# A transformer layer in three stages on eight cores: the order of loads and first work, the quantisation of weights, and who computes the late norms and roundings

## What was changed

The loads of SyncE, the programs of all engines up to step 0, and the bookkeeping of PSUM banks take a new order: the low-rank part of k and the first context come first, then Wk's first half, then q's, and v's last; the second halves follow the image weights in the order v, k, q. The low-rank q is split on VectorE instead of GpSimd, and so is the first half of Wv. There are fewer of keep_busy's matmuls at the start, behind waits of their own. The second queries of the first tile move from step 0 to step 2, where keep_busy ran. The weights are quantised in four pieces (steps 2, 3, 5, 6) instead of two (steps 1, 5), and finished on GpSimd in steps 7, 8, 10, 11 instead of 5 and 10. Three of the four late norms take 1/sqrt from one `pow` on GpSimd (variance to the power -0.5) instead of ten small VectorE instructions. In stage c GpSimd also adds the rounding constant to the first half of both tiles and takes it off again for three of four halves (two before).

```diff
@@ SyncE
-            load_lora("v")
             load_lora("k")
+            load_ctx(0)
             sp.dma_start(alpha[:], ...)
-            load_ctx(0)
             load_half(a_wk, d["Wk"], "k", 0)
             load_lora("q")
+            load_half(a_wq, rows_of(d["Wq"]), "q", 0)
+            load_lora("v")
             load_half(a_wv, d["Wv"], "v", 0)
...
             load_ipa(0)
-            load_half(a_wq, rows_of(d["Wq"]), "q", 0)
+            load_half(a_wv, d["Wv"], "v", 1)
+            load_half(a_wk, d["Wk"], "k", 1)
+            load_half(a_wq, rows_of(d["Wq"]), "q", 1)
...
-            load_half(a_wv, d["Wv"], "v", 1)
-            load_half(a_wq, rows_of(d["Wq"]), "q", 1)
-            load_half(a_wk, d["Wk"], "k", 1)
@@ GpSimd
+            def inverse_root(n, t):
+                pool.wait_ge(S["ln_var"], n)
+                pool.tensor_tensor(rstd[:, t:t + 1], var[:, t:t + 1], minus_half[:], ALU.pow).then_inc(S["rstd_ready"], 1)
+            def first_half(t):
+                pool.wait_ge(S["c2_unit"], 2 * t + 1)
+                part = hidden_by_block(hs[t], 0)
+                pool.tensor_tensor(part, part, hidden_unit(t, 0), ALU.add).then_inc(S["c2_sum_pool"], 1)
+                pool.wait_ge(S["c2_sum_pool"], t + 1)
+                wait(pool, S["hq_full"], t)
+                take_rounding_off(pool, t, 0, f"c2_done{t}")
...
-            queries_lora_low()
-            values_low(0)
             for i in range(STEPS):
                 key_columns(i)
                 if i == 1:
-                    values_low(1)
+                    values_low()
                 if i == 4:
                     split_ctx(1)
-                if i == 5:
-                    finish_weights(0)
-                if i == 10:
-                    finish_weights(1)
+                if i in (7, 8):
+                    finish_weights(i - 7)
+                if i in (10, 11):
+                    finish_weights(i - 8)
             stage_b_zeros()
+            inverse_root(3, 1)
             causal(0)
             causal(1)
-            c_hidden_rounded(0)
-            c_hidden_rounded(1)
+            inverse_root(4, 0)
+            inverse_root(5, 1)
+            first_half(0)
+            second_half()
+            first_half(1)
@@ ScalarE
             lora_high(0, "k")
-            lora_high(1, "v")
-            lora_high(2, "q")
             weight_high("k", 0, wk_hi, a_wk, "wk_hi_ready")
+            lora_high(1, "q")
             key_copy(0)
+            lora_high(2, "v")
+            key_copy(1)
+            query_copy(0)
+            weight_high("v", 0, wv_hi, a_wv, "wv_hi_ready")
             image_copy(0)
...
+            exps(0)
             weight_high("v", 1, wv_hi, a_wv, "wv_hi_ready")
+            exps(1)
+            value_copy(2)
             weight_high("k", 1, wk_hi, a_wk, "wk_hi_ready")
@@ VectorE
             merge("k", 0)
             merge("k", 1)
-            lora_low(1, "v")
+            xnT_copy()
             keys_low(0)
+            lora_low(1, "q")
+            merge("q", 0)
+            merge("q", 1)
+            lora_low(2, "v")
             merge("v", 0)
             merge("v", 1)
-            merge("q", 0)
-            xnT_copy()
-            merge("q", 1)
+            values_low()
+            maxima(0)
             merge("v", 2)
             merge("v", 3)
+            maxima(1)
             merge("k", 2)
             merge("k", 3)
-            maxima(0)
             keys_low(1)
-            merge("q", 2)
-            merge("q", 3)
             for i in range(STEPS):
                 norm(i)
...
-                if i == 1:
-                    quantise_weights(0)
+                if i in (2, 3):
+                    quantise_weights(i - 2)
...
-                if i == 5:
-                    quantise_weights(1)
+                if i in (5, 6):
+                    quantise_weights(i - 3)
@@ c_input
                 variances([t], 2 * TILES + t)
-                bit_root(slice(t, t + 1))
+                dve.wait_ge(S["rstd_ready"], t + 2)
                 normalise(cxn[:], t).then_inc(S["cxn_ready"], 1)
@@ TensorE
-            keep_busy(40, pv_bank)
+            keep_busy(34, pv_bank)
             lora_product("k", 0)
             lora_product("k", 1)
-            keep_busy(15, pv_bank)
-            lora_product("v", 0)
             first_transposes()
-            lora_product("v", 1)
-            keep_busy(16, pv_bank)
+            keep_busy(8, pv_bank)
+            pe.wait_ge(S["lora_merged"], nth("k", 1))
+            keep_busy(4, pv_bank)
+            pe.wait_ge(S["wk_hi_ready"], 1)
+            keep_busy(5, pv_bank)
             keys(0)
-            image_products(0)
             lora_product("q", 0)
             lora_product("q", 1)
+            keys(1)
+            pe.wait_ge(S["lora_merged"], nth("q", 0))
+            keep_busy(2, pv_bank)
+            queries(0)
+            lora_product("v", 0)
+            lora_product("v", 1)
+            image_products(0)
+            keys(2)
+            image_keys(0)
+            values(0)
+            scores(0)
+            values(1)
             lora_product("v", 2)
             lora_product("v", 3)
-            image_keys(0)
-            queries(0)
-            values(0)
             lora_product("k", 2)
-            keys(1)
             lora_product("k", 3)
-            scores(0)
-            values(1)
-            keys(2)
-            lora_product("q", 2)
```

More of the change, by code:

```diff
@@ L66 @@
 RSQRT_SLOPE, RSQRT_TOP = 0.703952253, 2.38924456
-MERGES = [("k", 0), ("k", 1), ("v", 0), ("v", 1), ("q", 0), ("q", 1), ("v", 2), ("v", 3), ("k", 2), ("k", 3),
+MERGES = [("k", 0), ("k", 1), ("q", 0), ("q", 1), ("v", 0), ("v", 1), ("v", 2), ("v", 3), ("k", 2), ("k", 3),
           ("q", 2), ("q", 3), ("o", 0), ("o", 1), ("o", 2), ("o", 3)]
@@ L107, in build @@
         rstd = sb("rstd", [P, TILES])
+        minus_half = sb("minus_half", [P, 1])
         newton = sb("newton", [P, TILES])
@@ L210, in build @@
             ld_lora_k ld_lora_v ld_lora_q ld_lora_o ld_k0 ld_k1 ld_v0 ld_v1 ld_q0 ld_q1 ld_o ctx_in
-            alpha_ready lora_hi lora_low q_lora_low lora_full lora_merged wk_hi_ready wv_hi_ready wk_split wv_split
+            alpha_ready lora_hi lora_low lora_full lora_merged wk_hi_ready wv_hi_ready wk_split wv_split
             ipa_full ipa_done vipa_in0 vipa_in1
-            ln_stats ln_aggr ln_var ln_step xn_ready xnT_full xnT_done
+            minus_half_ready rstd_ready ln_stats ln_aggr ln_var ln_step xn_ready xnT_full xnT_done
             ctx_hi_ready ctx_lo_ready ctx_split k_full k_done v_full v_done q_full q_done kipa_done
@@ L221, in build @@
             cxn_ready c1_amax c1_mask c1_unit c1_sum c1_done xq_full xq_done fc_full h_done
-            c2_amax c2_mask c2_unit c2_sum c2_done0 c2_done1 hq_full hq_done y_full c_biased y_done stored""".split()
+            c2_amax c2_mask c2_unit c2_sum c2_sum_pool c2_done0 c2_done1 c2_done_last hq_full hq_done y_full c_biased y_done stored""".split()
         S = {n: sem(n) for n in names}
@@ L229, in build @@
         wo_bank = [bank[7], bank[1]]
-        lora_bank = dict(zip(MERGES, (bank[n] for n in (0, 1, 2, 3, 2, 3, 4, 5, 4, 5, 6, 7, 7, 6, 7, 6))))
+        lora_bank = dict(zip(MERGES, (bank[n] for n in (0, 1, 2, 3, 4, 5, 4, 5, 6, 7, 6, 7, 7, 6, 7, 6))))
         ipa_bank = bank[7]
@@ L249, in half_of, with weight_piece, hidden_by_block, hidden_unit @@
             return slice(n % GROUPS * HALF, (n % GROUPS + 1) * HALF)
[L251 to L256, removed]
+        def weight_piece(f):
+            a, h = divmod(f, 2)
+            return a, slice(h * HK * D // 2, (h + 1) * HK * D // 2), slice(h * W_BLOCKS // 2, (h + 1) * W_BLOCKS // 2)
+        def hidden_by_block(tile, h):
+            return tile[:, h * 512:(h + 1) * 512].rearrange("p (n k) -> p n k", k=BLK)
+        def hidden_unit(t, h):
+            blocks = HID // BLK // 2
+            return c2_u[t][:, 1, h * blocks:(h + 1) * blocks].unsqueeze(2).to_broadcast([P, blocks, BLK])
+        def take_rounding_off(eng, t, h, done):
+            eng.tensor_tensor(hidden_by_block(hq, h), hidden_by_block(hs[t], h), hidden_unit(t, h), ALU.subtract).then_inc(S[done], 1)
         block = ctx.enter_context(nc.Block())
@@ L388, in split_ctx, with values_low @@
                 pool.wait_ge(S["ctx_split"], t + 1)
[L390 to L405, removed]
+            def values_low():
+                cols = slice(HALF, 2 * HALF)
+                pool.wait_ge(S["wv_hi_ready"], 2)
+                pool.wait_ge(S["wv_split"], 1)
                 pool.tensor_tensor(wv_lo[:, :, cols], a_wv[:, :, cols], wv_hi[:, :, cols].bitcast(F32), ALU.subtract).then_inc(S["wv_split"], 1)
@@ L416, in key_columns, with finish_weights @@
                 pool.tensor_copy(kT[i % RING][:, :, ORG:CTX], src).then_inc(S["kipa_done"], 1)
[L418 to L422, removed]
+            def finish_weights(f):
+                a, cols, part = weight_piece(f)
+                pool.wait_ge(S["wq_sum"], f + 1)
```

(127 more changed lines are left out.)

## The program it belongs to

```
x = x + cross_attention(layernorm(x), ctx)      # stage a
x = x + self_attention(layernorm(x))            # stage b
x = x + ffn(layernorm(x))                       # stage c
# x (32, 64, 256), ctx (32, 256, 192), 16 heads of 64, f32
# stage a: W and W's low-rank part (rank 32, scaled by alpha / 32)
q = x @ Wq + x @ q_down @ q_up * alpha_q / 32
k = org @ Wk + lora_k(org); v = org @ Wv + lora_v(org)     # org = ctx[:, :252]
out = attn(q, k, v) + attn(q, ipa @ Wk_ipa, ipa @ Wv_ipa)  # ipa = ctx[:, 252:]
a = out @ Wo + bo + lora_o(out)
# stage b: causal, with a relative term
logits = Q @ K.T / 8 + causal + (x @ Wr + br) @ b_nd[distance]
# stage c: each block of 32 along K shares an exponent, 3 bits of mantissa
block_quant(v): q = round(v / 2**(e - 3)) * 2**(e - 3), e = floor(log2(max|v|))
h = gelu(block_quant(x) @ block_quant(w_fc).T + b_fc)
y = block_quant(h) @ block_quant(w_proj).T + b_proj
```

## Baseline

| | |
|---|---|
| median, lowest, highest of 3 runs | 195.21, 193.45, 218.54 us |
| the profiled execution: time, span of its slowest core (core 5) | 194.6 us, 192.7 us |
| busy in that span | TensorE 169.6 (88%), VectorE 122.7 (64%), ScalarE 80.5 (42%), GpSimd 32.2 (17%) |
| keep_busy's matmuls, busy | 23.7 us, 96 of them |
| 0 to 24 us | TensorE 19.61 busy, VectorE 13.49; DMA 93% busy, 215 GB/s |
| 24 to 43 us | TensorE 16.34, VectorE 8.58; granted clock 0.91; DMA 91%, 233 GB/s |
| 43 to 64 us | TensorE 18.59, VectorE 15.67; DMA 36% |
| 64 to 80, 80 to 100 us | TensorE 15.16, 17.81 |
| 140 to 158, 158 to 174 us | TensorE 17.09, 14.25 |
| 179 to 193 us | TensorE 7.11, VectorE 10.01, GpSimd 2.10 in 2 instructions |

### Profiler output for the unedited kernel

How to read it: one execution, slowest core, us unless ns; L and a number is a source line. 1 busy time by engine, 2 the same in 40 slices (tenths; PEclk the granted TensorE clock), 3 DMA queues, 4 the chain that set the end, 5 groups by cost and what they waited for, 6 DMA issues and landing times.

```text
span 192.7 us, 4459 instructions; the slowest of 8 cores (187.0 to 192.7 us)
## 1 busy us (share of the span) xinstructions
PE 169.6 (88%) x1796; PEld 118.0 (61%) x1796; DVE 122.7 (64%) x339; ACT 80.5 (42%) x186; POOL 32.2 (17%) x40
## 2 busy tenths in 40 slices
PE   5986988798997799969999999999989999889553
PEld 2433438566473586847778777978658975664221
DVE  2656843358199996986537626560647919778993
ACT  2052141645255474737823755343123335315312
POOL 2004604440005900250010000000040040000220
PEclk9999996999999999999999999999999999999999
DMA  5999999955810000000694007003502510000001
GB/s 109 212 243 230 283 294 235 244 136 125 269 51 2 0 3 3 0 3 0 225 336 160 1 3 218 3 3 112 109 0 85 112 31 5 0 5 0 0 0 56
DMA packets 14426, 18.84 MB, mean 98 GB/s; under 512 B 5531, under 2 KB 9891, under 8 KB 14406
## 3 DMA queue, kind: packets, MB, share of 16 engines
q1 hardware_dynamic: 14406, 18.56, 36.3%
HBM read 17.17 MB, written 1.32 MB: 96 GB/s over the span
## 4 chain that ended last, share of the span: by engine, by line
PE 48%; DVE 21%; ACT 6%; DMA 5%; issue 4%; SPq 0%; DVEq 0%
PE bank L1262 8%; PE bank L1186 7%; PE bank L1115 6%; PE bank L1132 5%; DMA w_raw<-in_w_fc 5%; PE bank L1148 4%; DVE pr L787 3%; PE bank L1179 3%; PE bank L1099 3%; PE bank L1161 3%; DVE w_amax L813 2%; PE bank L1252 2%; ACT pr L513 2%; PE bank L1291 2%; DVE w_raw L819 2%
## 5 line engine op out<-in xcount | busy, mean ns | idle before, releaser
L1345 PE MATMUL bank<-fcrow,ones 128*128 128x512 bf16 x96 | 23.7, 401 | 2.0 <-POOL fcrow L441 2.0
L1345 PEld LDWEIGHTS bank<-fcrow,ones 128*128 128x128 bf16 x96 | 9.5, 102 | 14.0 <-issue 2.9
L490 ACT ACTIVATE kT<-bank 128x504 f32<-128x504 f32 x16 | 9.5, 592 | 17.3 <-PE bank L1115 17.2
L787 DVE TENSOR_SCALAR pr<-pr,rinv 128x252 f32<-128x252 f32 x32 | 15.8, 537 | 0.6
L513 ACT ACTIVATE pr<-bank,negmax 128x252 f32<-128x252 f32 x32 | 14.6, 465 | 0.0
L429 POOL TENSOR_SCALAR_AFFINE_SELECT ex<-ex 64x1024 f32<-64x1024 f32 x4 | 4.6, 1142 | 55.4 <-DMA ex<-z_scratch 55.3
L497 ACT ACTIVATE v<-bank 128x512 f32<-128x512 f32 (+1 forms) x16 | 9.6, 598 | 9.3 <-PE bank L1132 9.3
L1179 PEld LDWEIGHTS bank<-pT,v 128*64 128x64 f32 x256 | 8.8, 137 | 6.4 <-issue 3.2
L793 DVE COPY oT<-bank 128x128 f32<-128x128 f32 x16 | 4.6, 286 | 12.4 <-PE bank L1179 12.3
L1179 PE MATMUL bank<-pT,v 128*64 128x64 f32 x256 | 10.9, 228 | 1.1 <-ACT pT L519 1.1
L1148 PE MATMUL bank<-kT,qT 64*64 64x256 f32 x128 | 8.8, 388 | 3.2 <-ACT pr L513 2.2
(11 more groups left out here) (165 smaller groups left out, 377.3 us busy)
## 6 DMA issues: line engine op xcount, KB each, us to landing
w_ipa<-in_W_ipa SPq DMA_DIRECT2D x4, 384.0 KB, 13.8
ctx_raw<-in_ctxT SPq DMA_DIRECT2D x2, 512.0 KB, 12.6
a_wk<-in_Wk SPq DMA_DIRECT2D x2, 512.0 KB, 12.4
a_wv<-in_Wv SPq DMA_DIRECT2D x2, 512.0 KB, 13.1
a_wq<-in_Wq SPq DMA_DIRECT2D x2, 512.0 KB, 13.7
a_wo<-in_Wo SPq DMA_DIRECT2D x1, 1024.0 KB, 18.6
w_raw<-in_w_fc SPq DMA_DIRECT2D x1, 1024.0 KB, 9.3
w_raw<-in_w_proj SPq DMA_DIRECT2D x1, 1024.0 KB, 11.4
```

The source lines that it names most:

```text
L787: dve.tensor_scalar(pr[q][:, b, 0:ORG], pr[q][:, b, 0:ORG], rinv[q][:, 0, b:b + 1], None, ALU.mult)
L1345: pe.matmul(spare[:], ones[:], fcrow[:, 0:512], start=True, stop=True)
```

## Measured

Run time went down by 2.7%.

The changed kernel takes 189.63 us (median of 5 runs, 188.7 to 190.2) against 194.14 for the kernel before in the same session. The ratio is 0.9732, with a 95% interval of 0.9676 to 0.9787; a ratio is formed from undisturbed executions alone, so it isn't the quotient of two medians. The profiled execution took 188.7 us, and the span of its slowest core, core 4, is 186.9 us. TensorE was busy for 167.0 us of it, VectorE 116.1, ScalarE 81.0, GpSimd 32.1. The spans of the cores run from 180.5 to 186.9 us (187.0 to 192.7 before).

A forecast was written before the change was run, and what follows sets the result against it. TensorE was taken to bound first scores to stage b's end, load and ScalarE/VectorE order before, VectorE's serial chain in stage c. 3.5 + 1.5 + 1.4 + 1.0 = 7.4 us off 194.6 gave 187.2 us, between 182.5 and 191.8.

The forecast's parts named there:

- The opening: Before the first scores: reordered loads and work bring scores 5 us earlier, about 1.5 us given back, 3.5 us gained.
- give back about 1.5 us: Opening: splitting Wk's second half ahead of the first norm, and queries moved to step 2, lose about 1.5 us.
- the new order of loads: Opening: with v's low-rank part out of the way, k's weights land some 2 us earlier.
- the strongest way to the other side: Late w_fc, Wk's split stalling TensorE and its clock falling after shorter fillers lose the opening's gain: 195.5 us.
- The weights: Stage a's early steps: VectorE's 3.90 us wait for w_fc mostly vanishes with pieces two steps later, 1.5 us gained.
- shorter pieces hold the steps less: Weight quantisation on VectorE: smaller pieces delay the steps less, part of the 1.5 us gain for the weights.
- The norm: Stage c's chain, 175.16 to 177.19: one GpSimd instruction and two handovers, 0.6 us, replace ten instructions, 1.4 us gained.
- the norm of stage b hides behind TensorE: Stage b: its norm's time is hidden behind TensorE's work; no separate gain was given.
- The roundings: Stage c's end: three 0.7 us instructions leave VectorE, working until 187.74; five GpSimd instructions of 1.05 slow it, 1 us gained.

## Afterwards

### Why the prediction was right, and which of its steps were wrong

**The main cause.** The gain comes from an opening in which TensorE does the work that needs no image weights (keys, queries) before the image products instead of behind them, and it is kept only because the quantisation of w_fc was moved out of step 1, in pieces. The image products began at the same time (24.48 us on the median core before, 24.88 after), but the first scores followed them after 4.9 us instead of 11.2. Neither part does it alone. The four cells, all with the late part of the change, as ratios to the kernel before:

| | weights in steps 1 and 5, whole | in four pieces, steps 2, 3, 5, 6 |
|---|---|---|
| old opening | 0.9919 | 0.9946 |
| new opening | 1.0139 | 0.9732 |

With the pieces the new opening takes off 2.1% (0.9732 over 0.9946), about 4.2 us. With the weights as before it adds 2.2%: VectorE waits 4.29 us for w_fc in step 1, TensorE has no more work in hand and idles 6.44 us, and its clock falls to 1.2 GHz for 7 to 10 us.

The forecast was 187.2 us, between 182.5 and 191.8, from 194.6; it was 189.63, or 5.2 us by the ratio instead of 7.4. The direction and the range held. Term by term, on the slowest core of each trace:

**The opening, forecast 3.5 us: 5.4 measured, at the second scores.** It was right that k's high part had waited for the low-rank q and that GpSimd's work beside it had stretched the low part (3.38 us, now 1.23). The first scores came 4.0 us earlier (5 forecast). The step that failed is "give back about 1.5 us", through the split of Wk's second half ahead of the first norm and through the queries moved to step 2. By the second scores nothing was given back: with the queries (2.0 us) out of that stretch, they came 5.4 us earlier. In step 2 the queries cost nothing either. With the queries left in their old place and the weights in four pieces, the stretch from the second to the third scores took the same 15.6 us, and TensorE waited 3.2 us at its end instead of 2.5.

The forecast also gave a reason that the runs don't bear out for the time, the new order of loads. With the old loads put back alone the kernel took 190.70 us, ratio 0.9719 (0.9622 to 0.9817): no difference is shown, and about 1% either way stays open. So the order of the engines' work brings the gain of the opening; how much of it is TensorE's order and how much ScalarE's, VectorE's and GpSimd's was not separated. The loads did bring keys and queries earlier on the median core (queries at 20.58 us against 25.01 with the old loads), which ended 2.8 us sooner; the slowest core gained 0.1.

**What the forecast priced nowhere in the opening is the clock.** I named a falling clock only as part of the strongest way to the other side. It did fall, on the slowest cores: two cores idled 2.31 and 2.97 us there for the image weights, and their clock is at 1.2 GHz for 6.8 us. The kernel before had such a fall as well, of 3.4 us from about 29.5 us on, on three cores with its slowest among them. With six filler matmuls (whose product nobody reads) in that idle time the kernel took 186.84 us, ratio 0.9572, so this fall costs about 3 us of the time. The traces say the same: from the image products to the second scores the two cores took 18.7 and 18.4 us, the six whose clock held 15.7 to 15.8, and with the filler all 8 took 15.7 to 15.8. The slowest core gained only 5.8 us where the median gained 8.1, and most of its lag was there at the second scores: 3.8 us behind the median then, 4.3 at the end (1.3 and 2.0 before). Of the 3.8 us, 0.8 is a later landing of the image weights. The Trainium skill, "TensorE: Matmul & The Clock Gate", Part 1, has the array's clock at one of two levels, 1.2 or 2.4 GHz, by how busy it has been; the traces agree, with 512-column matmuls 0.43 us apart after the idle time and 0.23 us apart in the run with the filler.

**The weights, forecast 1.5 us: 0.3 measured** from the second to the fifth scores (37.21 us before, 36.87 after). The wait of 3.90 us for w_fc did vanish, and it had been costly there: from the second to the third scores the old kernel's slowest core took 15.1 us, and the cores that had waited under 1.3 us took 12.7. What the forecast missed is the price in the new place; "shorter pieces hold the steps less" is the step that failed. VectorE's first piece, one step later and not two, stands ahead of the maxima, TensorE waits 2.49 us behind it, and that stretch took 15.6 us with the pieces, on all 8 cores with the old opening and on 7 of 8 with the new (20.2 on the eighth, whose second image weights landed late). The next one took 10.3 us instead of 8.9, of which 0.8 is the clock, fallen for another 3.4 us on five of the eight cores, and only the third gave time back (11.0 us instead of 13.2). With the old opening the pieces brought nothing (0.9946 against 0.9919). They are a condition of the opening's gain, not a gain of their own; whether by their later step or by their size was not separated.

**The norm, forecast 1.4 us: 1.3 measured.** One `pow` of 0.56 us and two handovers stand in for ten instructions in 2.03 us. From the second tile's last residual addition to its quantised input all cores took 4.2 us, against 5.6 before. That the norm of stage b hides behind TensorE held as well: from the fifth scores of stage a to the second of stage b it took 69.1 us before and 69.3 after (between the medians).

**The roundings, forecast 1.0 us: 0.2 measured**, from the second input's quantisation to the end (11.16 us before, 10.95 after). Three instructions of 0.7 us left VectorE's program, but those that stayed grew: both additions took 1.42 us instead of 0.69, and three masks 0.53 instead of 0.17 (before, two of the four took 0.53 and 0.60), each beside a GpSimd instruction of 1.05. I had named that effect and given it too little. (VectorE's own work didn't end at 187.74 us in the kernel before, as the forecast read it, but with a second such instruction at 188.3; the sum doesn't use that.) The Trainium skill, "SBUF — State Buffer", "SBUF: two separate sides", says that VectorE and GpSimd share a pair of ports by a lock held for the whole instruction, for a VectorE instruction with two inputs in SBUF among others. The trace agrees for the additions, which have two such inputs and end 0.54 us after the GpSimd instruction beside them, nearly their own 0.69 us.

**Not forecast:** 1.2 us lost on the slowest core between the second scores of stage b and the additions behind them (2.66 us before, 3.83 after), where the loads of the relative term end last. Nothing ties it to the change: the stretch took 2.4 to 3.8 us on the 8 cores before and 2.5 to 3.9 after. The forecast landed near in part by luck: the opening brought 1.9 us more than its term, and the weights 1.2 and the roundings 0.8 less. Added up, 5.4 in the opening, 0.3 at the weights, 0.3 lost by the second scores of stage b, 1.2 lost there, 1.3 and 0.2 give the 5.8 us between the two spans within rounding.

### What to carry to other kernels

When work is pulled forward, look for the next thing that doesn't come forward with it (here w_fc, which still landed at about 50 us), and move its first user back by as much; the run that left it in place turned a gain of 2.7% into a loss of 1.4%. Price a new idle time of TensorE at what the matmuls behind it lose by the clock too, and look at the slowest core, not at the median: that is where a late load and a fallen clock meet. When work leaves a step where it waited, price the step that it goes to as well: here the wait had cost the slowest core 2.4 us, and the new place of the work took nearly all of it back.

### What the runs showed that was not expected

An idle time of 2.3 to 3.0 us in the opening, filled with six matmuls that compute nothing, was worth 1.6% of the whole kernel. The length of the idle time alone doesn't tell which core pays for it: in the changed kernel two cores lost the clock after 2.31 and 2.97 us, and six kept it after 1.20 to 2.57 us; in the run with the same opening and the old weights six cores lost it after 1.86 to 3.07 us, and one kept it after 2.54. And a VectorE mask over 128 x 16 elements, 0.17 us by itself, took 0.53 us beside GpSimd's instructions over 128 x 512, and ended 0.03 to 0.04 us after each of them: such small instructions are held up too, not only those with two large inputs.
